# Routed experts: results stored by tile and gathered at the end, in place of an accumulating scatter

## The chip, the cores and the metric

The kernel runs on one core of one Trainium2 chip. The metric is the device time of one execution in microseconds (us); a profiled execution also has a span, the time from its first recorded instruction to its last. The engines are PE (TensorE, the matmuls), ACT (ScalarE), DVE (VectorE), POOL (GpSimd) and SP, which here only issues DMAs.

## The reference, cut to what matters

Two layers of cross attention and feed-forward run over 4 x 256 tokens of width 512. The change lies in the last piece, the routed experts of layer 1. `x` is the residual, `h` the normalised row of a token:

```python
scores  = sigmoid(h @ gate_w.T)                  # 16 experts
top, ix = the 4 best of (scores + bias)          # per token
w       = top / sum(top)
out     = x + shared(h) + sum over the 4 of  w[k] * expert[ix[k]](h)
expert  = (silu(h @ Wg.T) * (h @ Wu.T)) @ Wd.T   # inner width 256
```

## The kernel before

**Stages.** Attention of layer 0 (about 0 to 600 us, all batches unrolled), its feed-forward, attention of layer 1 (to about 3350 us), and then, in the last 570 us, the mixture of experts, which is what the change edits.

**The expert stage.** All 1024 token rows are normalised into `xrow` and ranked by the gate. POOL scatters every row four times, once for each of its experts, with 32 indirect DMAs (L993) to `xs_d` in DRAM. There each expert owns a stretch of tiles of 256 rows; `slot_i` holds, for each token and choice, the row that it went to. Meanwhile PE runs the shared expert, and DVE adds its result to `x_all`, the residual of all tokens in SBUF. A table worked out on the chip says which expert and which place each of the 31 tiles (`TILES`, the most that can be needed) has. Tiles that are not needed are computed all the same, on a spare place.

**A tile j.** SP loads its rows (`load_rows`, into `xg`) and the weights of its expert (`load_gu`, `load_d`, 512 KB for each of the three matrices, into one of two buffers `raw_e`). Weights are split into a high and a low part for three-pass matmuls: ACT writes the highs (`gu_highs`, `d_highs`), POOL the lows of the first two matrices (`gu_lows`, four pieces, L972), DVE those of the third (`d_lows`). PE transposes the rows (`rows_transposed`, L1582), multiplies in two halves (`up(j, 0)`, `up(j, 1)`) and a tile later multiplies back (`down(j-1)`). In PE's order a tile is: half up, transposes of the next tile, half up, down of the tile before. `up(j)` waits for the tile's four `gu_lows` pieces on POOL.

**What becomes of the result.** A row of a tile carries, behind its 512 numbers, its token number and its 16 expert weights (`ROW` = 529). DVE picks weight and token number out of it (`rows_weights`, L2487 to L2491), ACT copies the result out of PSUM times the weight (`weighted_rows`, into `y_sb`), and POOL adds it to `acc_d` in DRAM with an indirect DMA that accumulates (`accumulate`, L983), two for each tile. Each waits for the landing of the one before, since two tiles can hold the same token. `acc_d` starts as a copy of `x_all`, and at the end SP copies it to the output (L740). Rows of `xs_d` that no token fills were set to zero at the start of the kernel, by 33 DMAs (L616).

Of the kernel before, what the change touches and what calls it, by code (L numbers as in the profile page):

```python
# [5 lines left out]
F32 = mybir.dt.float32  # L6
# [35 lines left out]
ROW = D + 1 + E1  # L42
# [7 lines left out]
def xattn_ffn_kernel(nc, x, ctx_t, mask, wqd, wqk, wdkv, wvu, ag_t, base_t, base_b, lora_b, wk, wv, wq, wo,  # L50
                     norms, gate_t, gate_bias, wg, wu, wd, out, x_mid):
    with ExitStack() as ctx:
# [417 lines left out]
        dma_wgu = [sem(f"dma_wgu{i}") for i in range(2)]  # L470
        dma_wd = [sem(f"dma_wd{i}") for i in range(2)]
        dma_sc = sem("dma_sc")
        dma_xg = [sem(f"dma_xg{i}") for i in range(2)]
        dma_init = sem("dma_init")
        dma_acc = sem("dma_acc")
# [10 lines left out]
        dve_wt = sem("dve_wt")  # L486
# [27 lines left out]
        xrow = spare(xrow_at, TOK, ROW)  # L514
        small = {"at": -(-(xrow_at + TOK * ROW) // 8) * 8}

# [22 lines left out]
        y_sb = [take("f", QT, D, at=i * QT * D) for i in range(2)]  # L539
        xg_at = m_at + 2048  # L540
        xg = [take("f", QT, ROW, at=xg_at + i * QT * ROW) for i in range(2)]
        xnT_g = [take("f", KT, P, at=xg_at + i * 512) for i in range(2)]
        cmp1 = [take("f", TOK * E1 * E1, at=a) for a in (xg_at, TOK * D + E_R)]
        assert xg_at + 2 * QT * ROW <= const_at
        gate_sb = little(KT, E1)
        bias_sb = little(E1)
        sc, rank, sel, wraw, run, slots, pick_k = [little(TOK, E1) for _ in range(7)]
        wsum = little(TOK)
        tri128 = little(P)
        e_base, e_num, n_e, nt_e, first_e, end_e = [little(E1) for _ in range(6)]  # L550
# [3 lines left out]
        onehot = little(TILES, E1)  # L554
# [3 lines left out]
        w_pick = little(QT, E1)  # L558
        w_tile = little(4, QT)
        id_tile = little(4, QT)  # L560
        fill = take("f", ROW, at=raw_at)
        xs_d = nc.dram_tensor("xs_d", (SPARE_TILE + 2, QT, P, ROW), F32, kind="Internal").ap()
        acc_d = nc.dram_tensor("acc_d", (TOK * P + P, D), F32, kind="Internal").ap()
# [13 lines left out]
        def _(sp):  # L577
# [34 lines left out]
            sp.wait_ge(pool_fill, 2)  # L612
            rows_all = xs_d.rearrange("r q p c -> p (r q) c")
            fills = (SPARE_TILE + 2) * QT // 4
            for i in range(fills):
                sp.dma_start(rows_all[:, 4 * i:4 * i + 4, :], strided(fill, 0, (0, 4), (1, ROW))).then_inc(dma_fill, 16)  # L616
            sp.dma_start(acc_d[TOK * P:], x[0, 0]).then_inc(dma_fill, 16)
            sp.wait_ge(dma_fill, 16 * (fills + 1))
# [89 lines left out]

            def load_rows(j):
                r = sp.value_load(table[0:1, 1, j:j + 1].bitcast(I32), min_val=0, max_val=SPARE_TILE)  # L710
                sp.dma_start(xg[j % 2], xs_d.rearrange("r q p c -> r p q c")[r]).then_inc(dma_xg[j % 2], 16)

# [14 lines left out]
            sp.wait_ge(dve_dn, TOK + DN0)  # L727
            sp.dma_start(acc_d[0:TOK * P].rearrange("(t p) d -> p t d", p=P), x_all).then_inc(dma_init, 16)
            for j in range(2, TILES):
# [3 lines left out]
                sp.wait_ge(dve_wt, j - 1)  # L733
# [5 lines left out]
            sp.wait_ge(dma_acc, 16 * QT * TILES)  # L739
            sp.dma_start(out.rearrange("b t p d -> (b t p) d"), acc_d[0:TOK * P]).then_inc(dma_out, 16)  # L740
            sp.wait_ge(dma_out, 16)

        @block.gpsimd
        def _(pool):
# [86 lines left out]
            def ctx_low(i, high_n):  # L831
# [8 lines left out]
            pool.iota(fill[:, D:D + 1], pattern=[[0, 1]], base=TOK * P, channel_multiplier=1,  # L840
                      allow_small_or_imprecise_dtypes=True).then_inc(pool_fill, 1)
            pool.wait_ge(pool_fill, 2)
# [117 lines left out]
            number(e_num, [[1, E1]], 0, 0)  # L960
            number(tile_num, [[1, TILES]], 0, 0)
            number(xrow[:, :, D:D + 1], [[P, TOK]], 0, 1)
            pool.wait_ge(pool_num, 5)
# [11 lines left out]
            def accumulate(j, q):  # L975

                n = QT * j + q
                pool.wait_ge(act_ev, n + 1)
                if n:
                    pool.wait_ge(dma_acc, 16 * n)  # L980
                else:
                    pool.wait_ge(dma_init, 16)
                pool.indirect_dma_start(  # L983
                    out=acc_d, out_offset=bass.IndirectOffsetOnAxis(ap=id_tile[:, j % 4, q:q + 1].bitcast(U32), axis=0),
                    in_=y_sb[j % 2][:, q, :], in_offset=None, compute_op=ALU.add).then_inc(dma_acc, 16)

            gu_lows(0, range(4))
            pool.wait_ge(dve_cw, 1)
# [28 lines left out]
        def _(pe):  # L1017
# [536 lines left out]
            def positions():  # L1554

                pe.wait_ge(dve_sel, 1)
                pe.wait_ge(pool_num, 6)
# [14 lines left out]
            def rows_transposed(j):  # L1572

                pe.wait_ge(dma_xg[j % 2], 16 * (j // 2 + 1))
# [60 lines left out]
        def _(act):  # L1635
# [954 lines left out]
```

## Time and profile before

| | us |
|---|---|
| three runs | 3921.68, 3921.82, 3922.94 (median 3921.82) |
| the profiled execution | 3922.25 |
| its span | 3920.5 |
| last accumulating DMA issued | 3907.22 |
| the copy to the output issued | 3911.84 |

PE is busy for 93% of the span, POOL for 39%. Those are means over stages; the stage of the experts has a character of its own, and it is read by itself below. The mean granted TensorE clock is 0.97 of full speed, where 1.0 is 2.4 GHz and 0.5 is 1.2 GHz.

### The profile page before, as it was taken

Reading aid. Unit: us, or ns where it says so; the run is one execution under the profiler, and the core shown is the slowest. Engines: PE = TensorE matmul, PEld = TensorE weight load, DVE = VectorE, ACT = ScalarE, POOL = GpSimd, SP = SyncE. Lnnn points to the kernel's source line nnn. Section 1 sums busy time; section 2 is a strip of 40 time slices with the busy share of each in tenths; the row PEclk is TensorE's granted clock in tenths of the full one; section 3 lists DMA queues with packets and bytes.
Section 4 is the critical chain, followed back from the end, with each engine's and each line's share of the span. In section 5 each row is a group of like instructions: output and inputs, shape, how many; then the busy total and the mean of one; then the engine's idle time right before and its main releaser. Section 6 shows DMA issues by size and latency. Waiting matters only on the chain.

```text
span 3920.5 us, 76837 instructions
## 1 busy us (share of the span) xinstructions
PE 3631.3 (93%) x24444; PEld 3261.3 (83%) x24444; DVE 2481.0 (63%) x5052; ACT 2171.3 (55%) x5217; POOL 1542.8 (39%) x1962
## 2 busy tenths in 40 slices
PE   7999998999999999999999999999999999667775
PEld 5777775999999999999989999989999998657665
DVE  5666664666666666666666666666666666634453
ACT  4888893555555655555555555556555555244553
POOL 4778795222222422222342222233222222255554
PEclk9999999999999999999999999999999999788887
DMA  9600001111001111000121010111010110277775
GB/s 347 220 1 1 34 1 41 58 35 40 27 27 38 72 38 38 27 32 27 32 88 33 27 32 27 34 67 52 27 32 27 35 40 22 98 229 179 191 197 120
DMA packets 96218, 263.86 MB, mean 67 GB/s; under 512 B 11920, under 2 KB 11920, under 8 KB 95888
## 3 DMA queue, kind: packets, MB, share of 16 engines
q1 hardware_dynamic: 84576, 237.00, 18.4%
q0 software_dynamic: 11488, 24.93, 3.4%
q8 instruction: 82, 1.34, 0.1%
q14 instruction: 72, 0.59, 0.0%
HBM read 193.88 MB, written 70.37 MB: 67 GB/s over the span
## 4 chain that ended last, share of the span: by engine, by line
PE 78%; DMA 6%; DVE 5%; issue 5%; POOL 3%; ACT 2%; DVEq 0%; POOLq 0%; SPq 0%; ACTq 0%
PE ps L1010 52%; PE ps L1347 9%; DMA acc_d<-arena_f,spare 5%; DVE arena_r L2014 2%; PE ps L1090 2%; PE ps L1130 2%; PE ps L1111 2%; PE ps L1131 2%; PE ps L1125 1%; PE ps L1154 1%; PE ps L1449 1%; POOL xs_d L993 1%; ACT arena_r L1639 1%; PE ps L1268 1%; PE ps L1464 1%
## 5 line engine op out<-in xcount | busy, mean ns | idle before, releaser
L1010 PE MATMUL ps<-arena_r 128*128 128x256 f32 (+3 forms) x17364 | 2732.0, 310 | 139.3 <-POOL arena_r L972 99.4
L1010 PEld LDWEIGHTS ps<-arena_r 128*128 128x128 f32 (+1 forms) x17364 | 2386.4, 190 | 303.6 <-POOL arena_r L972 110.3
L1639 ACT ACTIVATE arena_r<-ps 128x512 fp32r<-128x512 f32 (+6 forms) x1608 | 738.2, 476 | 701.5 <-PE ps L1347 377.0
L2014 DVE TENSOR_TENSOR arena_r<-ps,arena_r 128x512 fp32r<-128x512 f32 (+4 forms) x1532 | 792.3, 530 | 485.7 <-ACT arena_r L1639 474.7
L2062 DVE CUSTOM_DVE_ANT_0 arena_f<-ps,arena_f 128x801 f32<-128x801 f32 (+1 forms) x512 | 523.4, 1022 | 259.3 <-PE ps L1010 237.1
L780 POOL CAST arena_r<-arena_f 128x512 fp32r<-128x512 f32 x196 | 121.0, 617 | 1124.6 <-PE ps L1010 962.5
L1347 PE MATMUL ps<-arena_f 128*128 128x128 f32 (+1 forms) x3328 | 505.4, 274 | 39.8 <-DVE arena_r L2014 21.3
L1773 ACT ACTIVATE arena_f<-arena_f 128x1601 f32<-128x1601 f32 x256 | 418.0, 1633 | 129.5 <-DVE arena_f L2066 129.2
L1639 ACT ACTIVATE arena_r<-arena_f 128x512 fp32r<-128x512 f32 (+1 forms) x749 | 386.8, 539 | 124.7 <-DVE arena_f L2506 84.3
L1347 PEld LDWEIGHTS ps<-arena_f 128*128 128x128 f32 (+1 forms) x3328 | 378.7, 140 | 59.4 <-DVE arena_r L2014 28.6
L2088 DVE TENSOR_REDUCE arena_f<-ps 128x1 f32<-128x800 f32 (+1 forms) x256 | 252.3, 991 | 157.4 <-PE ps L1090 154.3
L810 POOL TENSOR_TENSOR arena_r<-arena_f,arena_r 128x512 fp32r<-128x512 f32 x235 | 298.9, 1288 | 72.4 <-ACT arena_r L1639 71.9
L1826 ACT ACTIVATE arena_f<-ps 128x128 f32<-128x128 f32 (+1 forms) x416 | 115.8, 278 | 320.5 <-PE ps L1010 309.5
L2183 DVE SCALAR_TENSOR_TENSOR arena_f<-ps,arena_f 128x512 f32<-128x512 f32 x256 | 189.7, 748 | 85.4 <-PE ps L1010 85.4
L895 POOL TENSOR_TENSOR arena_f<-arena_f 128x1 f32<-128x1 f32 (+1 forms) x416 | 225.2, 541 | 34.6
L2014 DVE TENSOR_TENSOR arena_r<-arena_f,arena_r 128x256 fp32r<-128x256 f32 (+1 forms) x386 | 226.9, 601 | 15.7 <-ACT arena_r L1639 15.5
L892 POOL TENSOR_SCALAR arena_f<-arena_f 128x1 f32<-128x1 f32 (+1 forms) x416 | 79.4, 191 | 373.0 <-ACT arena_f L1826 370.2
L783 POOL TENSOR_TENSOR arena_r<-arena_f,arena_r 128x512 fp32r<-128x512 f32 x196 | 216.1, 1103 | 15.7
L972 POOL TENSOR_TENSOR arena_r<-arena_f,arena_r 128x512 fp32r<-128x512 f32 x128 | 192.1, 1768 | 14.2 <-ACT arena_r L1639 14.2
L1111 PE MATMUL ps<-arena_r 128*128 128x512 f32 (+1 forms) x416 | 191.5, 461 | 1.4 <-ACT arena_r L1639 0.9
L1680 ACT ACTIVATE arena_f<-ps 128x512 f32<-128x512 f32 (+1 forms) x278 | 165.1, 597 | 43.9 <-PE ps L1111 42.3
L1130 PE MATMUL ps<-arena_r 128*128 128x512 f32 x352 | 168.4, 478 | 4.1 <-POOL arena_r L810 3.0
(179 smaller groups left out, 3205.3 us busy)
## 6 DMA issues: line engine op xcount, KB each, us to landing
xs_d<-arena_f SPq DMA_DIRECT2D x33, 1058.0 KB, 16.1
arena_f<-in_wq SPq DMA_DIRECT2D x66, 512.0 KB, 3.6
arena_f<-in_wo SPq DMA_DIRECT2D x64, 512.0 KB, 3.6
spare<-in_ctx_t SPq DMA_DIRECT2D x32, 800.5 KB, 8.0
arena_f<-xs_d SPq DMA_DIRECT2D x31, 529.0 KB, 5.1
arena_f<-in_wg SPq DMA_DIRECT2D x32, 512.0 KB, 5.2
arena_f<-in_wu SPq DMA_DIRECT2D x32, 512.0 KB, 6.4
arena_f<-in_wd SPq DMA_DIRECT2D x32, 512.0 KB, 3.8
```

The lines of the kernel that those rows point to most:

```text
L783: return pool.tensor_tensor(dsts[1], src, raw(dsts[0]), ALU.subtract)
L810: pool.tensor_tensor(p_lo[i % 4], p_f[k % RING0], raw(p_hi[i % 4]), ALU.subtract).then_inc(pool_l0, 1)
L895: pool.tensor_tensor(rk[0:n, t:t + 1], mid[0:n, 0:1], half_exp[0:n, 0:1], ALU.pow).then_inc(pool_rk, 1)
L1010: ins = pe.matmul(dst, left[a], right[c], start=start and n == 0, stop=stop and n == len(parts) - 1)
L1111: pe.matmul(ps[0:n, T[k % 2], :], k0[p // PAIRS % 2][:, t * P:t * P + n], q0[p % 4], start=True, stop=True).then_inc(pe_st, 1)
L1130: pe.matmul(ps[:, Y, :], keys, p_hi[i % 4][0:n], start=t == 0, stop=False)
L1347: ins = pe.transpose(ps[0:n, plan.bank(("T", s)), c:c + P], probs[:, j % 2, q, t * P:t * P + n], ident)
L1639: return act.activation(dst, src, ACT.Copy, **kw)
L1773: act.activation(probs[:, j % 2, q, 0:NK], probs[:, j % 2, q, 0:NK], ACT.Exp, bias=negmax[:, j % 2, q:q + 1], accum_out=rowsum[:, j % GRP, ...
L2014: return dve.tensor_tensor(dst, src, raw(hi), ALU.subtract)
L2062: dve.tensor_tensor_reduce(dst, s_half(h, w), mask_sb[:, q, k0_:k0_ + w], 1.0, first, ALU.add, ALU.max, acc).then_inc(dve_s, 1)
L2088: dve.tensor_reduce(mneg[:, p % 2, n % 8:n % 8 + 1], s_half(h, HALVES[h][1]), AX_X, ALU.max, negate=True).then_inc(dve_mq, 1)
```

## The change

- **No accumulating DMA.** `accumulate`, `acc_d`, its first copy and the waits on them go. ACT copies a tile's result out of PSUM unweighted (`rows_out`), and SP stores it, 512 KB in one piece, to the tile's own place in `ys_d` (`store_rows`), four tiles later in SP's order.
- **At the end**, POOL issues 32 indirect gathers, one for each 128 tokens and choice, from `ys_d` to a ring of eight places in SBUF, by the same `slot_i` that scattered the rows. DVE multiplies each by its weight column and adds it to `x_all` in one instruction, and SP stores `x_all` in eight pieces to the output.
- **Weights** no longer travel with the rows: `ROW` falls from 529 to 512, `rows_weights` goes, and DVE works out the 32 weight columns `w_k` once, by 8 small instructions.
- **A second buffer is cleared:** `ys_d` gets its zeros by a copy of `xs_d`, 34 MB from DRAM to DRAM in four DMAs, which SP issues in the middle of layer 0.

```diff
@@ SP, in layer 0 @@
                 sp.wait_ge(pe_k0, 4 * (b - 1))
                 load_ctx(b)
+            for i in range(FILLS):
+                part = slice(i * (SPARE_TILE + 1) // FILLS, (i + 1) * (SPARE_TILE + 1) // FILLS)
+                sp.dma_start(ys_d[part], xs_d[part]).then_inc(dma_fill, 16)
             sp.wait_ge(pe_k0, 4 * B)
+            sp.wait_ge(dma_fill, 16 * (fills + FILLS))
@@ SP, experts @@
+            def store_rows(j):
+                r = place_of(j)
+                sp.wait_ge(act_ev, QT * (j + 1))
+                if j:
+                    sp.wait_ge(dma_ys[(j - 1) % 2], CTX0 + 16 * ((j - 1) // 2 + 1))
+                sp.dma_start(ys_d.rearrange("r q p c -> r p q c")[r], y_sb[j % 2]).then_inc(dma_ys[j % 2], 16)
...
-            sp.wait_ge(dve_dn, TOK + DN0)
-            sp.dma_start(acc_d[0:TOK * P].rearrange("(t p) d -> p t d", p=P), x_all).then_inc(dma_init, 16)
             for j in range(2, TILES):
...
-                sp.wait_ge(dve_wt, j - 1)
...
                 load_d(e, s)
-            sp.wait_ge(dma_acc, 16 * QT * TILES)
-            sp.dma_start(out.rearrange("b t p d -> (b t p) d"), acc_d[0:TOK * P]).then_inc(dma_out, 16)
-            sp.wait_ge(dma_out, 16)
+                if j >= 4:
+                    store_rows(j - 4)
+            for j in range(TILES - 4, TILES):
+                store_rows(j)
+            for t in range(TOK):
+                sp.wait_ge(dve_sum, WK + TOPK * (t + 1))
+                sp.dma_start(out[t // QT, t % QT], x_all[:, t, :]).then_inc(dma_out, 16)
@@ POOL @@
-            for j in range(TILES):
-                for q in range(QT):
-                    if j >= 2:
-                        accumulate(j - 2, q)
-                    if j + 1 < TILES:
-                        gu_lows(j + 2, range(2 * q, 2 * q + 2))
-            for j in range(TILES - 2, TILES):
-                for q in range(QT):
-                    accumulate(j, q)
+            for j in range(TILES - 1):
+                gu_lows(j + 2, range(4))
+            ys_rows = ys_d.rearrange("r q p c -> (r q p) c")
+            for i in range(2):
+                pool.wait_ge(dma_ys[i], CTX0 + 16 * ((TILES + 1 - i) // 2))
+            for t in range(TOK):
+                for k in range(TOPK):
+                    n = TOPK * t + k
+                    if n >= RING1:
+                        pool.wait_ge(dve_sum, WK + n - RING1 + 1)
+                    pool.indirect_dma_start(
+                        out=xrow[:, n % RING1, :], out_offset=None, in_=ys_rows,
+                        in_offset=bass.IndirectOffsetOnAxis(ap=slot_i[:, t, k:k + 1].bitcast(U32), axis=0),
+                    ).then_inc(dma_row[n % RING1], 16)
@@ ACT @@
-            def weighted_rows(j):
-                act.wait_ge(dve_wt, j + 1)
+            def rows_out(j):
                 if j == 0:
-                    act.wait_ge(dma_init, 16)
+                    act.wait_ge(dma_sc, 16 * TOK * TOPK)
                 if j >= 2:
-                    act.wait_ge(dma_acc, 16 * QT * (j - 1))
+                    act.wait_ge(dma_ys[j % 2], CTX0 + 16 * (j // 2))
                 for q in range(QT):
                     act.wait_ge(pe_dn, TOK + QT * j + q + 1)
-                    copy(y_sb[j % 2][:, q, :], ps[:, 6 + q, :], scale=w_tile[:, j % 4, q:q + 1]).then_inc(act_ev, 1)
+                    copy(y_sb[j % 2][:, q, :], ps[:, 6 + q, :]).then_inc(act_ev, 1)
@@ DVE @@
+            for k in range(TOPK):
+                link(b, dve.scalar_tensor_tensor(out=pick_k, in0=rank, scalar=float(k), in1=cw, op0=ALU.is_equal,
+                                                 op1=ALU.mult))
+                dve.tensor_reduce(strided(w_k[:, 0, :], k, (TOPK, TOK)), pick_k, AX_X, ALU.add).then_inc(dve_sum, 1)
...
+            for t in range(TOK):
+                for k in range(TOPK):
+                    n = TOPK * t + k
+                    dve.wait_ge(dma_row[n % RING1], 16 * (n // RING1 + 1))
+                    dve.wait_ge(dve_sum, WK + n)
+                    dve.scalar_tensor_tensor(out=x_all[:, t, :], in0=xrow[:, n % RING1, :],
+                                             scalar=w_k[:, t, k:k + 1], in1=x_all[:, t, :], op0=ALU.mult,
+                                             op1=ALU.add).then_inc(dve_sum, 1)
```

POOL's order before, from the last row scatter on (`spare_...` is a piece of SBUF, 8_94 the token numbers, `arena_r` and `arena_f` hold the weights' split and raw parts; brackets name the semaphores waited for):

```order
L993 DMA xs_d<-spare_4232_64,spare_32_91 16896x529 x31
L972 TENSOR_TENSOR arena_r<-arena_f,arena_r 128x512 [waits act_whg] x12
L983 DMA acc_d<-arena_f,spare_8_94 1152x512 [waits dma_init,act_ev]
L972 TENSOR_TENSOR arena_r<-arena_f,arena_r 128x512 [waits act_whg] x2
L983 DMA acc_d<-arena_f,spare_8_94 1152x512 [waits dma_acc,act_ev]
L972 TENSOR_TENSOR arena_r<-arena_f,arena_r 128x512 [waits act_whg] x2
L983 DMA acc_d<-arena_f,spare_8_94 1152x512 [waits dma_acc,act_ev]
```

POOL's order with the change, the same place to the end (4096_64 is `xrow`, 32_90 is `slot_i`):

```order
L988 DMA xs_d<-spare_4096_64,spare_32_90 16896x512 x31
L980 TENSOR_TENSOR arena_r<-arena_f,arena_r 128x512 [waits act_whg] x124
L1003 DMA spare_4096_64<-ys_d,spare_32_90 128x512 [waits dma_ctx0_3,dma_ctx0_2]
L1003 DMA spare_4096_64<-ys_d,spare_32_90 128x512 x7
L1003 DMA spare_4096_64<-ys_d,spare_32_90 128x512 [waits dve_sum] x24
```

Before, a DMA that waits for a landing stands between each two pieces of the weight split; now the 124 pieces follow each other with no wait but for ACT, and the gathers stand behind all of them.

SP's order of one tile of the loop before, from the load of its rows to the next tile's first read of the table (`TENSOR_LOAD`):

```order
L711 DMA arena_f<-xs_d 128x2x529
L700 ISA [waits pool_wl]
L700 DMA arena_f<-in_wg 128x1024
L701 DMA arena_f<-in_wu 128x1024
L704 DMA arena_f<-in_wd 128x1024 [waits dve_wl]
L707 TENSOR_LOAD spare_62_89
```

The same with the change (`dma_ctx0_2` and `dma_ctx0_3` count the stores):

```order
L715 DMA arena_f<-xs_d 128x2x512
L701 ISA [waits pool_wl]
L701 DMA arena_f<-in_wg 128x1024
L702 DMA arena_f<-in_wu 128x1024
L705 DMA arena_f<-in_wd 128x1024 [waits dve_wl]
L711 TENSOR_LOAD spare_62_88
L711 ISA x2
L722 ISA [waits dma_ctx0_2,act_ev]
L722 DMA ys_d<-spare_4096_64 128x2x512
L708 TENSOR_LOAD spare_62_88
```

A table read, two waits and the store now stand between the load of one tile's third matrix and the next tile's rows and weights.

## Rows read from the trace of the kernel before

**Rows 1.** Windows of the expert stage: us, busy by engine (instructions), PEclk, DMA share, GB/s.

```profile
3462.00:3484.00 22.00, 21.52 (x150) 20.59 (x151) 10.93 (x22) 12.14 (x26) 10.06 (x9) 0.89 0.85 305
3484.00:3876.00 392.00, 293.32 (x1881) 271.15 (x1879) 193.31 (x305) 188.67 (x390) 231.73 (x168) 0.87 0.72 185
```

**Rows 2.** The chain that ended last, one turn: start us, us, what.

```profile
3542.04 9.47 DMA acc_d<-arena_f,spare
...
3552.24 1.55 POOL acc_d L983
3553.79 2.53 POOL arena_r L972 x2
3556.37 5.49 PE ps L1010 x24
```

**Rows 3.** Waits, 3484 to 3912 us: us in total, times, longest.

```profile
POOL acc_d L983 <- DMA acc_d<-arena_f,spare: 125.9, 45, 6.9
...
PE ps L1010 <- POOL arena_r L972: 98.9, 22, 8.7
```

**Rows 4.** Line L983: count, ns min/median/max, first and last start.

```profile
L983 POOL DMA_INDIRECT acc_d<-arena_f,spare x62: 1540/1551/2057, 3484.0 to 3907.2; - x62
```

**Rows 5.** Timeline of PE, two places: start, us, what, count, [idle before].

```profile
3474.59 5.86 PE L1010 MATMUL ps<-arena_r 128*128 128x256 f32 x36
3480.93 3.11 PE L1010 MATMUL ps<-arena_r 128*128 128x256 f32 x24 [0.48 <-POOL arena_r L972]
...
3675.15 1.07 PE L1582 MATMUL ps<-arena_f 128*128 128x128 f32 x8
...
3684.55 1.03 PE L1582 MATMUL ps<-arena_f 128*128 128x128 f32 x8
```

**Rows 6.** Timeline of POOL: the last row scatter, then four gu_lows.

```profile
3450.66 0.96 POOL L993 DMA_INDIRECT xs_d<-spare,spare  x1 [0.30 <-issue]
3451.64 4.91 POOL L972 TENSOR_TENSOR arena_r<-arena_f,arena_r 128x512 fp32r<-128x512 f32 x4
```

**Rows 7.** SP's issues of one tile, timeline.

```profile
3569.14 0.33 SPq L704 DMA_DIRECT2D arena_f<-in_wd  x1
...
3571.87 0.38 SPq L701 DMA_DIRECT2D arena_f<-in_wu  x1
```

**Rows 8.** DMA issues of the whole run: count, KB each, median us to landing.

```profile
arena_f<-in_wu SPq DMA_DIRECT2D x32, 512.0 KB, 6.4
...
x_mid<-arena_f SPq DMA_DIRECT2D x7, 512.0 KB, 2.8
...
out_x<-acc_d SPq DMA_DIRECT2D x1, 8.3
```

**Rows 9.** Timeline: DVE against POOL's weight split, and against its scatters.

```profile
3507.08 4.93 DVE L2014 TENSOR_TENSOR arena_r<-arena_f,arena_r 128x256 fp32r<-128x256 f32 x3
3507.42 3.08 POOL L972 TENSOR_TENSOR arena_r<-arena_f,arena_r 128x512 fp32r<-128x512 f32 x2
...
3417.24 1.29 DVE L2014 TENSOR_TENSOR arena_r<-arena_f,arena_r 128x512 fp32r<-128x512 f32 x2
...
3417.81 0.96 POOL L993 DMA_INDIRECT xs_d<-spare,spare  x1 [0.30 <-issue]
```

**Rows 10.** Line L993: landing of the 32 row scatters.

```profile
DMA to landing us min/median/max: 2.8/3.1/7.9
```

**Rows 11.** Timeline: ACT copying a result out, and SP's last issue.

```profile
3886.68 0.69 ACT L1639 ACTIVATE arena_f<-ps,spare 128x512 f32<-128x512 f32 x1 [0.59 <-PE ps L1010]
...
3911.84 0.56 SPq L740 DMA_DIRECT2D out_x<-acc_d  x1
```

**Rows 12.** Costliest groups: count, busy us, mean ns, idle before.

```profile
L2183 DVE SCALAR_TENSOR_TENSOR arena_f<-ps,arena_f 128x512 f32<-128x512 f32 x256 | 189.7, 748 | 85.4 <-PE ps L1010 85.4
```

**Rows 13.** SP's issues in layer 0, timeline, around the new copy's place.

```profile
172.64 1.95 SPq L592 DMA_DIRECT2D spare<-in_ctx_t  x4
...
451.65 2.14 SPq L630 DMA_DIRECT2D spare<-in_ctx_t  x4
```

More of the change, by code:

```diff
@@ L41 @@
 SPARE_TILE = E1 * CAP
-ROW = D + 1 + E1
+RING1 = 8
+FILLS = 4
+WK = TOPK
 SHARED = 4
@@ L469, in xattn_ffn_kernel @@
         dma_fill = sem("dma_fill")
-        dma_wgu = [sem(f"dma_wgu{i}") for i in range(2)]
-        dma_wd = [sem(f"dma_wd{i}") for i in range(2)]
+        dma_wgu, dma_wd = dma_wqk[0:2], dma_wqk[2:4]
+        WQK0, CTX0 = 32, B // 2 * 16
         dma_sc = sem("dma_sc")
-        dma_xg = [sem(f"dma_xg{i}") for i in range(2)]
-        dma_init = sem("dma_init")
-        dma_acc = sem("dma_acc")
+        dma_xg, dma_ys = dma_ctx[0][0:2], dma_ctx[0][2:4]
+        dma_row = [sem(f"dma_row{i}") for i in range(RING1)]
         pool_fill = sem("pool_fill")
@@ L513, in xattn_ffn_kernel @@
         xrow_at = zt_at + 8 * S
-        xrow = spare(xrow_at, TOK, ROW)
-        small = {"at": -(-(xrow_at + TOK * ROW) // 8) * 8}
+        xrow = spare(xrow_at, TOK, D)
+        y_sb = [xrow[:, i * QT:(i + 1) * QT, :] for i in range(2)]
+        small = {"at": -(-(xrow_at + TOK * D) // 8) * 8}
         def little(*dims):
@@ L538, in xattn_ffn_kernel @@
         zf = take("f", 2, 512, at=m_at + 1024)
-        y_sb = [take("f", QT, D, at=i * QT * D) for i in range(2)]
         xg_at = m_at + 2048
-        xg = [take("f", QT, ROW, at=xg_at + i * QT * ROW) for i in range(2)]
+        xg = [take("f", QT, D, at=xg_at + i * QT * D) for i in range(2)]
         xnT_g = [take("f", KT, P, at=xg_at + i * 512) for i in range(2)]
         cmp1 = [take("f", TOK * E1 * E1, at=a) for a in (xg_at, TOK * D + E_R)]
-        assert xg_at + 2 * QT * ROW <= const_at
+        assert xg_at + 2 * QT * D <= const_at
         gate_sb = little(KT, E1)
         bias_sb = little(E1)
-        sc, rank, sel, wraw, run, slots, pick_k = [little(TOK, E1) for _ in range(7)]
+        sc, rank, sel, wraw, run, slots, pick_k, cw = [little(TOK, E1) for _ in range(8)]
         wsum = little(TOK)
         tri128 = little(P)
-        e_base, e_num, n_e, nt_e, first_e, end_e = [little(E1) for _ in range(6)]
+        e_base, n_e, nt_e, first_e, end_e = [little(E1) for _ in range(5)]
         sums_e = little(E1, E1)
@@ L557, in xattn_ffn_kernel @@
         slot_i = little(TOK, TOPK)
[L558 to L563, printed above, removed]
+        w_k = little(TOK, TOPK)
+        fill = take("f", D, at=raw_at)
+        xs_d = nc.dram_tensor("xs_d", (SPARE_TILE + 2, QT, P, D), F32, kind="Internal").ap()
+        ys_d = nc.dram_tensor("ys_d", (SPARE_TILE + 1, QT, P, D), F32, kind="Internal").ap()
         CONSTS = 12
@@ L615, in _ @@
             for i in range(fills):
[L616 to L618 removed]
+                sp.dma_start(rows_all[:, 4 * i:4 * i + 4, :], strided(fill, 0, (0, 4), (1, D))).then_inc(dma_fill, 16)
+            sp.wait_ge(dma_fill, 16 * fills)
             sp.dma_start(kv_part(1), wk[0]).then_inc(dma_raw[1], 16)
@@ L973, in gu_lows @@
                                        ALU.subtract).then_inc(pool_wl, 1)
[L975 to L985, printed above, removed]
             gu_lows(0, range(4))
-            pool.wait_ge(dve_cw, 1)
             pool.wait_ge(dve_slot, 1)
```

49 lines of the change are left out of this document (18 added, 31 removed).

## The prediction

> **What bounds the kernel now.** I read the windows of the expert stage first [rows 1]. In its first 22 us, before any result is added to DRAM, PE is busy 21.52 of 22 us. In the 392 us after that it is busy 293 of 392, POOL 232, and the granted clock is 0.87 of the 2.4 GHz level. No engine fills that stretch, so some wait does. The chain of waits names it [rows 2]: an accumulating DMA (9.47 us, part of it spent behind a weight split on POOL), then POOL issuing the next (1.55), then two pieces of the split (2.53), and only then PE's next half tile, at 5.49 us for 24 matmuls that take 3.11 where PE has not paused [rows 5]. The table of waits says the same in sums [rows 3]: POOL waits 126 us for accumulating DMAs, and PE waits 99 us for POOL's split. So the weights are late because POOL stands in line behind landings, although the split itself is short: four pieces take 4.91 us [rows 6].
>
> The pace follows from the line of the accumulating DMA alone [rows 4]: 62 of them start between 3484.0 and 3907.2 us, a step of 423.2 / 61 = 6.94 us, and two make a tile, 13.9 us.
>
> **What a tile costs without them.** From one tile's transposes to the next, with PE never idle between, is 3684.55 - 3675.15 = 9.40 us [rows 5]. That is the least that a tile can take, and I take it for all 28 tiles from the third to the last but one, if nothing else paces them. What could:
>
> - POOL: 4.91 us of 9.40. The split starts when ACT writes the first high, about 1.2 us into PE's tile (ACT copies a result of 0.69 us first [rows 11]) and ends near 6.7. PE wants it at 9.4.
> - DMA: three matrices, rows and the store are 5 x 512 KB = 2.62 MB a tile. The first window moved 305 GB/s at a share of 0.85 [rows 1], so about 359 at full use: 7.3 us. At the rate of the long window, 185 / 0.72 = 257 GB/s, it is 10.2 us, which is over 9.40; but that window holds the accumulating DMAs, and the one without them is the nearer row.
> - SP: it loads tile j's third matrix when DVE has split an older one, some 8.6 us into a PE tile (DVE can't start that before POOL's split ends near 6.7, and three operations follow, 4.93 us of which about 3 were such waiting [rows 9]). From there to the issue of the next weights is 2.7 us [rows 7]; the new table read and store add about 1.0 (an estimate: 0.38 for an issue, the rest for half of the two reads in those 2.7). Landing takes 6.4 [rows 8]. So weights land at 8.6 + 3.7 + 6.4 = 18.7 us and are wanted two tiles later at 2 x 9.4 + 1.2 = 20.0. It holds, with 1.3 us to spare.
> - The store itself: ACT writes a result to one of two buffers. The store of tile j - 2 is issued some 9.6 us into tile j and lands about 3 to 6 us later; ACT wants the buffer at the end of tile j + 1, 18 us in. What stands behind that wait on ACT, the highs of the next weights, isn't held.
>
> **The sum, in time of the profiled execution.** The start of the stage stays: the eight small DVE operations that come ahead of the shared expert's products lie under the 32 scatters that POOL issues meanwhile, 32 x 1.26 = 40 us [rows 6]; a microsecond or two of them in the open would be their price without that cover.
>
> 1. The third tile starts at 3480.93 less the 0.48 that PE waited for POOL [rows 5]: 3480.45.
> 2. 28 tiles x 9.40 = 263.2: 3743.65.
> 3. The last tile up, and the two last downs: 9.4 + half of 5.86 [rows 5] = 12.3: 3756.0.
> 4. ACT copies the last result out, 0.69 and 0.2 of handing over [rows 11]: 3756.9.
> 5. Its store waits for the one before, which is three us old by then, and lands in 2.8 like the stores of 512 KB to x_mid [rows 8], with 0.4 for waking: 3760.1. All this lies in the open, and so does what follows, since all gathers stand behind the last store.
> 6. 32 gathers. The trace has no gather. The nearest row is the scatter of 128 rows of the same size by the same kind of index [rows 6]: 0.96 + 0.30 between two, 1.26 us. Above it lies the accumulating DMA, 1.55 + 0.30 = 1.85 [rows 4]. I take 1.26 since a gather, like the scatter, adds nothing. 31 x 1.26 = 39.1, and the landing of the last, 3.1 [rows 10]: 3802.3. The ring doesn't hold them: eight steps are 10 us, a landing and DVE's part 4.
> 7. DVE's multiply and add of 128 x 512: 0.75 [rows 12]. Its others run between the gathers.
> 8. The last eighth of the output, 256 KB: at most the 2.8 of a store of twice that [rows 8], and 0.2: 3806.1. The span ended 0.4 after the last landing (3911.84 + 8.3 = 3920.1 [rows 8, 11], of 3920.5): 3806.5.
>
> That is 114 us under 3920.5. The execution's own time lies 1.75 above its span, so 3808.2; the median of the runs lies 0.4 below that of the profiled one. I say **3808**.
>
> Booked at nothing: the copy of 34 MB in layer 0. SP issues it behind the loads of 172.64 us and next has something to do at 451.65 [rows 13]. At the rate of the one DRAM to DRAM copy of the trace (2.1 MB in 8.3 us [rows 8], 253 GB/s) it takes 135 of those 277 us. Without that cover, below 123 GB/s, the context for layer 1 would be loaded late, and that load would be in the open only when layer 0 is over, near 600 us.
>
> **A rule that speaks against the gathers.** DVE's multiply and add reads two operands from SBUF while POOL issues the next gather. In the trace, DVE operations of this kind that met POOL's split took 4.93 us for three [rows 9]; beside POOL's scatter, two of them ran 1.29 us and the scatter took its usual 0.96 [rows 9]. So by these rows the gathers keep 1.26.
> The Trainium skill, page "SBUF — State Buffer", section "Who interferes with whom", says that a VectorE instruction with two SBUF inputs and a GpSimd instruction that reads SBUF shut each other out for a whole instruction. The first pair of rows agrees with that; the second shows no sign of it for an indirect DMA. If it held there, it would be the second rival below.
>
> **The rivals.**
>
> - *Loads pace the tiles.* The spare 1.3 us of SP's chain is thin, and weights that come later than that hold ACT, POOL and PE in turn. At the long window's rate a tile takes 10.2 us, 28 x 0.8 = 22 more: 3830. Landings 3 us later than the 6.4 make it (18.7 + 3 - 1.2) / 2 = 10.25, the same. For it: DMA share is 0.72 to 0.85 already. Against: the accumulating traffic goes. 18%.
> - *Gathers are stretched.* Each waits out DVE's 0.75: 2.01 us, 31 x 0.75 = 23 more, 3831; as dear as the accumulating issue, 1.85, 3826. 15%.
> - *Slower than before.* A gather doesn't overlap the next: each waits for the one before, as the accumulating ones did, at their step of 6.94 [rows 4]: 31 x 5.68 = 176 more, 3984. The point is 1.26 + 114 / 31 = 4.9 us a gather. Against it: nothing in the order of POOL waits before the ninth, and the scatters went out every 1.26 us with landings of 3.1, so three were under way at once. 3%.
> - *The change frees nothing,* because the split was late for another reason, the weights' DMA. The waits give POOL's lateness to the accumulating DMAs in 126 us of POOL's idle time [rows 3]; and PE ran without a pause before they began [rows 1]. 2%, near 3920.
>
> **How the numbers follow.** The forecast has 60%; its own range is 3798 (the gathers at 0.96, the stores landing a little sooner) to 3820. The two middle rivals reach to about 3835, both together to 3853. For 8 in 10 I take 3796 to 3842. What a measurement of this kernel can tell from no change is about 0.2%, 8 us. Faster by more than that: 60 + 18 + 15 and 2 for what I haven't thought of, 95%; within it 2%; slower 3%.
>
> **What would show it.** In the changed kernel, PE's transposes should follow each other at 9.4 to 9.6 us from the third tile on, with a clock of 1.00 and no wait for POOL's split over a microsecond. If loads pace them, ACT's first high waits for the weights' DMA in most tiles. After the last store, POOL's gathers should start 1.26 us apart, and the last output DMA should be issued some 46 us after the last store is. SP's load at 451 us should not move. I'm wrong if tiles take over 10 us, if gathers take over 1.5, or if layer 1 starts later.

## The result, and the profile after

| | us |
|---|---|
| before, four runs on this chip | 3921.68 to 3923.35, median 3922.38 |
| after, four runs | 3803.53 to 3810.93, median 3806.19 |
| ratio | 0.9705, 95% interval 0.9688 to 0.9722 |
| after, profiled execution and its span | 3807.0 and 3805.3 |

The change saves 116 us. The forecast was 3808, and the time lies inside its range.

Windows of the expert stage, the columns as in [rows 1]: two up to the last full tile, then the gathers.

```profile
3462.00:3484.00 22.00, 21.68 (x170) 20.99 (x170) 13.55 (x21) 16.60 (x36) 15.37 (x12) 0.99 0.69 243
3484.00:3745.00 261.00, 261.00 (x1895) 247.25 (x1895) 136.11 (x224) 186.89 (x386) 136.62 (x109) 1.00 0.79 272
...
3765.00:3805.00 40.00, 0.00 (x0) 0.00 (x0) 20.43 (x27) 0.00 (x0) 26.54 (x25) 0.50 0.72 219
```

PE is now busy for the whole 261 us, at a granted clock of 1.00, where it was busy for three quarters of its 392 at 0.87. In the last window it has nothing to do. What shows the pace is PE's timeline, at line L1583, the transposes of a tile's rows (the third, two in the middle, the last):

```profile
3470.68 1.04 PE L1583 MATMUL ps<-arena_f 128*128 128x128 f32 x8
...
3601.83 1.04 PE L1583 MATMUL ps<-arena_f 128*128 128x128 f32 x8
...
3611.20 1.04 PE L1583 MATMUL ps<-arena_f 128*128 128x128 f32 x8
...
3732.97 1.04 PE L1583 MATMUL ps<-arena_f 128*128 128x128 f32 x8
```

28 tiles take 262.29 us, 9.37 each, and any two neighbours in the middle show the same 9.37. The table of waits from 3480 to 3745 us has these as its first and its last row, where [rows 3] had POOL and PE waiting:

```profile
POOL arena_r L980 <- ACT arena_r L1640: 119.6, 28, 4.7
...
ACT arena_r L1640 <- DMA arena_f<-in_wu: 0.2, 1, 0.2
```

PE waits for POOL's split no more. POOL itself waits, for ACT's highs; and ACT waits for the weights' DMA once, 0.2 us.

The tail, in the timeline behind the last tile (last copy out of PSUM, first gathers, four events in the middle, the last gather and the last multiply-add):

```profile
3750.88 0.60 ACT L1640 ACTIVATE spare<-ps 128x512 f32<-128x512 f32 x1 [0.70 <-PE ps L1011]
3754.93 0.99 POOL L1003 DMA_INDIRECT spare<-ys_d,spare  x1 [18.41 <-DMA ys_d<-spare]
3756.23 0.96 POOL L1003 DMA_INDIRECT spare<-ys_d,spare  x1 [0.30 <-issue]
...
3765.52 0.75 DVE L2522 SCALAR_TENSOR_TENSOR arena_f<-spare,spare,arena_f 128x512 f32<-128x512 f32 x1 [0.89 <-DMA spare<-ys_d,spare]
3765.76 1.33 POOL L1003 DMA_INDIRECT spare<-ys_d,spare  x1 [0.31 <-issue]
3767.38 0.75 DVE L2522 SCALAR_TENSOR_TENSOR arena_f<-spare,spare,arena_f 128x512 f32<-128x512 f32 x1 [1.11 <-DMA spare<-ys_d,spare]
3767.39 0.95 POOL L1003 DMA_INDIRECT spare<-ys_d,spare  x1 [0.30 <-issue]
...
3797.39 1.46 POOL L1003 DMA_INDIRECT spare<-ys_d,spare  x1 [0.30 <-DVE arena_f L2522]
...
3802.07 0.75 DVE L2522 SCALAR_TENSOR_TENSOR arena_f<-spare,spare,arena_f 128x512 f32<-128x512 f32 x1 [0.84 <-DMA spare<-ys_d,spare]
```

31 steps in 42.46 us make 1.37 a gather. The first two steps are the expected 1.26 to 1.30, while DVE has nothing to do yet. The line of the gathers gives their durations in ns (least, median, most) and, in its last row, their landing:

```profile
L1003 POOL DMA_INDIRECT spare<-ys_d,spare x32: 942/952/1472, 3754.9 to 3797.4; - x32
...
DMA to landing us min/median/max: 3.3/3.9/4.7
```

SP's waits in layer 0 show where the copy of 34 MB went:

```profile
SPq L631 <- PE ps L1155: 166.3, 1, 166.3
SPq L629 <- DMA ys_d<-xs_d: 107.6, 1, 107.6
```

After 107.6 us of waiting for the copy, SP still waits 166.3 for PE before its next load, which starts at 450.10 against 451.65 [rows 13]. The copy is hidden with room to spare.

Put together from the two traces: between the transposes of the fourth tile and of the last the change saves 382.87 - 252.91 = 130.0 us, and it is 3.8 early at the fourth. But from the last tile's transposes to the end of the span it takes 72.3 us, where the kernel before took 53.8: the gathers give 18.6 us back.

### The profile page after: what moved, and what is told of

It reads as the page before. It is cut to its first block, busy times and chain, and to the rows that moved or that the text cites. A ratio compares the mean times of both kernels' runs of the same rounds, so it can differ in the third digit from the quotient of the medians.

```text
span 3805.3 us, 76891 instructions
## 1 busy us (share of the span) xinstructions
PE 3591.1 (94%) x24444; PEld 3230.7 (85%) x24444; DVE 2450.4 (64%) x4998; ACT 2170.5 (57%) x5217; POOL 1479.0 (39%) x1929
## 4 chain that ended last, share of the span: by engine, by line
PE 86%; issue 4%; DVE 4%; POOL 3%; ACT 1%; DMA 1%; DVEq 0%; SPq 0%; POOLq 0%; ACTq 0%
PE ps L1011 59%; PE ps L1348 9%; PE ps L1131 2%; PE ps L1112 2%; PE ps L1091 2%; PE ps L1132 2%; PE ps L1126 1%; PE ps L1155 1%; PE ps L1450 1%; DVE arena_r L2014 1%; POOL xs_d L988 1%; PE ps L1465 1%; PE ps L1269 1%; ACT arena_r L1640 1%; DVE arena_f L2062 1%
## 5 line engine op out<-in xcount | busy, mean ns | idle before, releaser
L1011 PE MATMUL ps<-arena_r 128*128 128x256 f32 (+3 forms) x17364 | 2696.5, 308 | 42.0 <-DVE arena_r L2014 15.4
L1011 PEld LDWEIGHTS ps<-arena_r 128*128 128x128 f32 (+1 forms) x17364 | 2360.2, 188 | 198.2 <-DVE arena_r L2014 23.3
L823 POOL TENSOR_TENSOR arena_r<-arena_f,arena_r 128x512 fp32r<-128x512 f32 x235 | 298.9, 1288 | 73.9 <-ACT arena_r L1640 73.4
L796 POOL TENSOR_TENSOR arena_r<-arena_f,arena_r 128x512 fp32r<-128x512 f32 x196 | 216.1, 1102 | 15.7
L980 POOL TENSOR_TENSOR arena_r<-arena_f,arena_r 128x512 fp32r<-128x512 f32 x128 | 162.0, 1296 | 130.1 <-ACT arena_r L1640 130.1
L2014 DVE TENSOR_TENSOR arena_r<-arena_f,arena_r 128x256 fp32r<-128x256 f32 (+1 forms) x386 | 202.5, 537 | 15.7 <-ACT arena_r L1640 15.5
```

The costliest lines, as they stand in the source:

```text
L796: return pool.tensor_tensor(dsts[1], src, raw(dsts[0]), ALU.subtract)
L823: pool.tensor_tensor(p_lo[i % 4], p_f[k % RING0], raw(p_hi[i % 4]), ALU.subtract).then_inc(pool_l0, 1)
L1011: ins = pe.matmul(dst, left[a], right[c], start=start and n == 0, stop=stop and n == len(parts) - 1)
L2014: return dve.tensor_tensor(dst, src, raw(hi), ALU.subtract)
```

## The experiments

On the chip of e1 to e4 the kernel before took 3926.97 us, on that of e5 to e8 3924.97, so that differences of two or three microseconds to the 3806.19 above say nothing; where such matter, the traces are compared. The pace of a tile is read in each trace from the start of its transposes, in the fourth tile and in the last, 27 tiles apart; the clock is the mean granted clock between the two:

| kernel | fourth, us | last, us | a tile | clock | median time |
|---|---|---|---|---|---|
| before | 3483.88 | 3866.75 | 14.18 | 0.87 | 3922.38 |
| e3, before with the split first | 3482.57 | 3886.70 | 14.97 | 0.84 | 3949.45 |
| e4, before with rows of their own | 3481.12 | 3792.12 | 11.52 | 0.94 | 3830.81 |
| e5, both | 3483.30 | 3768.60 | 10.57 | 1.00 | 3804.45 |
| after | 3480.06 | 3732.97 | 9.37 | 1.00 | 3806.19 |
| e6, after with two stores | 3479.09 | 3744.43 | 9.83 | 0.99 | 3820.30 |
| e7, after with two passes | 3478.05 | 3722.42 | 9.05 | 0.92 | 3791.61 |
| e8, after with rows scattered back | 3480.20 | 3733.10 | 9.37 | 1.00 | 3790.23 |

In the kernels with a clock below 1.00 PE's own work takes longer as well: 24 matmuls 5.49 us before [rows 2], for 3.11 [rows 5]. So a part of what a wait costs comes by the clock; no run parts the two.

The theory was the prediction's: the landing of one accumulating DMA after another, with the split in line behind it on POOL, made the tile; without them PE alone does. The rivals to tell apart were which part of that line counts (landing, order, issue, traffic), and whether PE or the weights' way bounds the changed kernel.

**e3: before, the split ahead of both accumulating DMAs.**

```diff
             for j in range(TILES):
+                if j + 1 < TILES:
+                    gu_lows(j + 2, range(4))
                 for q in range(QT):
                     if j >= 2:
                         accumulate(j - 2, q)
-                    if j + 1 < TILES:
-                        gu_lows(j + 2, range(2 * q, 2 * q + 2))
```

> The kernel before, with one change: POOL does all four pieces of a tile's weight split ahead of the two accumulating DMAs, not two and two. Theory (the two landings in a row set the pace whatever POOL does between): a tile costs the split, 4.9, two issues of 1.05 and one landing of 5.1, 12.1 us in place of 13.8, and the time is about 3870. Rival (the split's place behind the landings is all that costs): a tile falls below 10.5 us and the time below 3825.

Measured: 3949.45 us, ratio 1.0056 (1.0036 to 1.0076). Slower, by half a percent; neither theory had that. The timeline of POOL, with one row of DVE:

```profile
3586.45 1.55 POOL L983 DMA_INDIRECT acc_d<-arena_f,spare  x1 [4.18 <-DMA acc_d<-arena_f,spare]
...
3595.34 0.19 DVE L2487 TENSOR_TENSOR spare<-arena_f,spare 128x32 f32<-128x32 f32 x1 [7.33 <-DMA acc_d<-arena_f,spare]
...
3595.98 1.55 POOL L983 DMA_INDIRECT acc_d<-arena_f,spare  x1 [2.93 <-DMA acc_d<-arena_f,spare]
...
3601.36 1.55 POOL L983 DMA_INDIRECT acc_d<-arena_f,spare  x1 [3.82 <-DMA acc_d<-arena_f,spare]
```

Each accumulating DMA still waits for the landing of the one before: 9.5 us for the one that is issued just behind the loads of the next rows and weights (SP issues those at 3585.06 to 3586.06), 5.4 for the other, together 14.9 a tile. The split no longer stands behind them, but DVE does: it waits 7.33 us for a landing before it may pick the next token numbers, and with it the lows of the transposed rows that PE needs. So the series of landings is by itself longer than a whole tile of before, 14.18, and it makes little difference which engine stands behind it. The split's place on POOL was where the series showed, not what made it.

**e4: before, the accumulating DMAs each to rows of their own.** They need not wait for each other then. The new buffer gets its zeros by 31 copies in layer 0, and ACT and DVE wait for the DMAs of the tile that had the same place before, no longer for all.

```diff
-                if n:
-                    pool.wait_ge(dma_acc, 16 * n)
-                else:
+                if not n:
                     pool.wait_ge(dma_init, 16)
                 pool.indirect_dma_start(
-                    out=acc_d, out_offset=bass.IndirectOffsetOnAxis(ap=id_tile[:, j % 4, q:q + 1].bitcast(U32), axis=0),
-                    in_=y_sb[j % 2][:, q, :], in_offset=None, compute_op=ALU.add).then_inc(dma_acc, 16)
+                    out=own_d, out_offset=bass.IndirectOffsetOnAxis(ap=own_i[:, n:n + 1].bitcast(U32), axis=0),
+                    in_=y_sb[j % 2][:, q, :], in_offset=None,
+                    compute_op=ALU.add).then_inc(dma_accs[j % 2 * QT + q], 16)
```

> The kernel before, whose accumulating DMAs add each to rows of their own in another buffer, with no wait for the landing of the one before; the routed experts' results are so left out of the output. As many accumulating DMAs, of the same size. Theory (the waiting for landings is what costs): tiles run at 9.4 to 9.8 us, PE's pace, and the time is about 3785. Rival (the accumulating traffic itself slows the weights' loads, or its issue of 1.55 us fills POOL): tiles take 10.5 us or more, and the time is 3820 or more.

Measured: 3830.81 us, ratio 0.9754 (0.9734 to 0.9773), with 11.52 us a tile: on the far side of the 3820. The landings are off the path; POOL's timeline over one tile, with two rows of DVE and one of ACT, shows what stays:

```profile
3584.88 1.55 POOL L992 DMA_INDIRECT own_d<-arena_f,spare  x1 [3.13 <-ACT arena_f L1649]
...
3585.91 3.10 POOL L983 TENSOR_TENSOR arena_r<-arena_f,arena_r 128x512 fp32r<-128x512 f32 x2
...
3589.17 1.56 POOL L992 DMA_INDIRECT own_d<-arena_f,spare  x1 [0.17 <-issue]
...
3590.20 3.05 POOL L983 TENSOR_TENSOR arena_r<-arena_f,arena_r 128x512 fp32r<-128x512 f32 x2
3590.47 4.28 DVE L2025 TENSOR_TENSOR arena_r<-arena_f,arena_r 128x256 fp32r<-128x256 f32 x3
...
3594.68 0.41 DVE L2518 TENSOR_TENSOR arena_f<-arena_f,ps 128x256 f32<-128x256 f32 x1
...
3595.44 1.25 ACT L1649 ACTIVATE arena_f<-ps,spare 128x512 f32<-128x512 f32 x2
...
3596.39 1.55 POOL L992 DMA_INDIRECT own_d<-arena_f,spare  x1 [3.13 <-ACT arena_f L1649]
```

It is a ring without slack: two issues and four pieces, 8.4 us on POOL from 3584.88 to 3593.25, then 3.13 until the next issue may start. In these DVE ends its lows, of which three take 4.28 us beside POOL's pieces (1.62 in e5, at 3584.71, beside a DMA's issue), and its product; behind that, in ACT's order, stands the copy of the result on which the issue waits. So the split stands behind an issue that waits for a result, and the result behind operations that the split holds up. What the order on POOL is worth in this, e5 tells.

**e5: both.** The edit of e3 in the kernel of e4.

> The kernel before with both halves of its queue undone: the accumulating DMAs go to rows of their own and wait only for their own buffer (the routed results are left out of the output, as in the own-rows run), and all four split pieces stand ahead of them on GpSimd. In the own-rows run a tile takes (3792.12 - 3481.12)/27 = 11.52 us, against 9.37 in the changed kernel, and the matmuls wait for GpSimd's pieces there. Theory: what is left of the loop in that run is the two accumulating issues of 1.55 us ahead of the pieces, so with the pieces first the tile falls to 9.4 and the time by 28 x 2.1 = 60 us, 3830.8 to about 3771. Rival: what is left is the accumulating DMAs' own load on the DMA rings (landing 7.2 us at the median, DMA share 0.86), so the tile stays above 11 and the time at 3815 or more.

Measured: 3804.45 us, ratio 0.9693 (0.9675 to 0.9710); 10.57 us a tile, between the two theories. The order was worth 0.95 us a tile, 26 in all. The rest is a wait that neither theory had. Waits from 3480 to 3745 us, and the place in DVE's timeline:

```profile
DVE spare L2499 <- DMA own_d<-arena_f,spare: 47.5, 24, 2.8
```

```profile
3582.73 0.57 DVE L2499 TENSOR_TENSOR spare<-arena_f,spare 128x32 f32<-128x32 f32 x1 [2.34 <-DMA own_d<-arena_f,spare]
```

DVE waits in 24 tiles, 2.0 us each, for the accumulating DMAs of the tile four before, before it overwrites that tile's token numbers, and the lows of PE's rows come after that, as in e3. In e4 and e5 no DMA reads these numbers any more; the wait is left over from the kernel before, so that landings are not quite off the path here. So of the 4.81 us that the change takes off a tile, the kernels before it lose 2.66 with the landings in series (before to e4), 0.95 with the order on POOL (to e5), and 1.20 go with that wait and whatever else the indirect adds cost (to after); no run parts these. The shares hold for this order of steps: the split's place alone gained nothing (e3). That e5 with its slower tiles matches the change's time is the tail: 35.6 us from its last transposes to the end of its span, for the change's 72.3.

**e1: after, without gathers and multiply-adds.** The output is `x_all` as it stands.

```diff
-            for t in range(TOK):
-                for k in range(TOPK):
...
-                    pool.indirect_dma_start(
...
+            pool.sem_inc(dma_row[0], 16)
```

> Leaves out the 32 gathers and the 32 multiply-adds behind them; the output is the residual with the shared expert, stored after the last tile is stored. Theory (the whole tail lies in the open): the time falls by the gathers' 42.5 us, the last landing of 4.7 and one DVE operation of 0.75, about 48 us, to 3758. Rival (part of the tail lies under the last tiles or under the output's stores): it falls by less than 40, to 3766 or more.

Measured: 3764.37 us, ratio 0.9585 (0.9566 to 0.9604), between the numbers. The gathers cost 3806.19 - 3764.37 = 42 us net. The 6 us over the expected 3758 are mostly the output, whose eight stores here are issued all together,

```profile
3754.91 4.48 SPq L753 DMA_DIRECT2D out_x<-arena_f  x8
```

and the span ends at 3762.7, 7.8 us on; with gathers it ends 2.5 us behind the last multiply-add (3802.82), since seven of the eight are hidden.

**e2: after, DVE's add reads one operand from PSUM.** ACT multiplies a gathered row by its weight into PSUM, DVE adds that to the residual.

```diff
+                copy(ps[:, n % 4, :], xrow[:, n % RING1, :], scale=w_k[:, t, k:k + 1]).then_inc(act_lg, 1)
...
-                    dve.scalar_tensor_tensor(out=x_all[:, t, :], in0=xrow[:, n % RING1, :],
-                                             scalar=w_k[:, t, k:k + 1], in1=x_all[:, t, :], op0=ALU.mult,
-                                             op1=ALU.add).then_inc(dve_sum, 1)
+                    dve.tensor_tensor(x_all[:, t, :], x_all[:, t, :], ps[:, n % 4, :], ALU.add).then_inc(dve_sum, 1)
```

> ACT multiplies each gathered row by its weight into PSUM, and DVE adds from there, so that no DVE operation of the tail reads two operands from SBUF. Theory (a DVE operation with two SBUF operands holds up the gather that POOL begins meanwhile): the step between gathers falls from 1.37 to 1.26 us, none of POOL's issues is longer than 1.1, and the time falls by about 3 us, to 3803. Rival (1.37 is what a gather costs): the step stays at 1.37.

Measured: 3803.19 us (3801.11 to 3805.22), ratio 0.9682 (0.9666 to 0.9698). The times overlap those of the changed kernel; the line of the gathers is plain:

```profile
L1003 POOL DMA_INDIRECT spare<-ys_d,spare x32: 942/943/994, 3756.4 to 3795.2; - x32
```

(3795.2 - 3756.4) / 31 = 1.25 us a gather, and none over 0.99, where some took 1.47. So it is DVE's instruction with two operands in SBUF that stretches a gather's issue.

**e6: after, every result stored twice.**

```diff
...
-                sp.dma_start(ys_d.rearrange("r q p c -> r p q c")[r], y_sb[j % 2]).then_inc(dma_ys[j % 2], 16)
+                for dst in (ys_d, ys2_d):
+                    sp.dma_start(dst.rearrange("r q p c -> r p q c")[r], y_sb[j % 2]).then_inc(dma_ys[j % 2], 16)
```

> The changed kernel with every tile's result stored a second time, to a copy that nobody reads: one more DMA issue of 512 KB a tile on SyncE ahead of the next tile's loads. The read of the table and the store put about 1.9 us on SyncE's way to the up projection's weights in the changed kernel. Theory A (the weights land just as ScalarE asks for them, with at most 0.3 us to spare): the second store, by about 0.6 us of issue and 512 KB of traffic, lengthens the tile to about 10.1, and the time by 28 x 0.7 = 20 us, 3806 to about 3827. Theory B (1.3 us to spare, as the prediction's chain had it, TensorE is the bound): the tile stays at 9.4 to 9.5 and the time under 3812.

Measured: 3820.30 us, ratio 0.9733 (0.9715 to 0.9751), 9.83 us a tile: between A and B, nearer to A. Waits from 3480 to 3745 us:

```profile
ACT arena_r L1642 <- DMA arena_f<-in_wu: 26.3, 20, 3.8
...
PEld ps L1013 <- POOL arena_r L982: 12.5, 10, 2.7
PE ps L1013 <- POOL arena_r L982: 8.5, 7, 2.2
```

Most tiles still take 9.37, and ten take more. ACT is late for want of weights in 20 tiles, 1.3 us each, so the spare time that the prediction gave this chain is used up by one more issue and 512 KB. But PE loses only 27 x (9.83 - 9.37) = 12.4 us: its matmuls wait 8.5 us for POOL's split, and the other 4 go into matmuls that take longer, at a clock of 0.99. Behind ACT's wait there is a second margin, which the prediction had left out.

**e7: after, with two passes of three in the experts' matmuls.**

```diff
-                                      [v[:, k, :] for v in xt_hl[j % 2]], THREE, k == 0, k == KT - 1)
+                                      [v[:, k, :] for v in xt_hl[j % 2]], THREE[:2], k == 0, k == KT - 1)
...
-                                      [dn_w((j + 1) % 2, part)[:, it, :] for part in range(2)], THREE, it == 0,
+                                      [dn_w((j + 1) % 2, part)[:, it, :] for part in range(2)], THREE[:2], it == 0,
```

> The changed kernel with two of the three passes in the experts' matmuls; the pass of the left high part with the right low part is left out, so the results are coarser. TensorE's work in a tile falls from 9.37 us to 1.04 + 4 passes' worth of six, about 6.7 us. Theory: the weights' way (the release of the raw tiles by the splits, SyncE's issues, the landing) is only just shorter than TensorE's and bounds the tile at about 8.9 us, so the time falls only by 28 x 0.45 = 13 us to about 3793. Rival: TensorE alone is the bound with room behind it, the tile falls to about 6.7 us and the time to about 3730.

Measured: 3791.61 us (3787.25 and 3795.97), ratio 0.9660 (0.9642 to 0.9677), 9.05 us a tile, near the theory's numbers. Of the third of PE's products that is gone almost nothing comes back, since PE now waits for POOL's split in 26 tiles. Waits from 3480 to 3745 us, and two of POOL's splits:

```profile
ACT arena_r L1640 <- DVE arena_f L2499: 67.4, 30, 2.4
...
PE ps L1011 <- POOL arena_r L980: 45.8, 26, 3.2
...
ACT arena_r L1640 <- DMA arena_f<-in_wu: 7.9, 14, 1.2
```

```profile
3597.49 5.19 POOL L980 TENSOR_TENSOR arena_r<-arena_f,arena_r 128x512 fp32r<-128x512 f32 x4 [3.84 <-ACT arena_r L1640]
...
3606.19 5.23 POOL L980 TENSOR_TENSOR arena_r<-arena_f,arena_r 128x512 fp32r<-128x512 f32 x4 [3.50 <-ACT arena_r L1640]
```

The mechanism is only in part the theory's. The loads hold ACT in 14 tiles, 7.9 us in all. Mostly ACT waits for DVE's product, which stands behind lows that POOL's split holds up, as in e4; and the next split waits for ACT. Where no load was late this ring took 8.70 us from one split to the next (3597.49 to 3606.19). Ring and loads together make 9.05 us a tile, with PE at a clock of 0.92: less work on PE gains only 0.32 of 9.37. The change stopped where the bounds nearly meet.

**e8: after, the rows scattered back instead of gathered.** POOL stores each tile's rows, behind the split, with two plain indirect DMAs to the place of their token and choice; at the end SP loads the four rows of every token in 8 pieces of 1 MB. The rows carry their numbers again (`ROW` = 528), and DVE picks them.

```diff
             for j in range(TILES - 1):
-                gu_lows(j + 2, range(4))
...
+            def rows_back(j):
+                pool.wait_ge(dve_wt, j + 1)
+                for q in range(QT):
+                    pool.wait_ge(act_ev, QT * j + q + 1)
...
+                        out=y_d, out_offset=bass.IndirectOffsetOnAxis(ap=id_tile[:, j % 4, q:q + 1].bitcast(U32), axis=0),
+                        in_=y_sb[j % 2][:, q, :], in_offset=None).then_inc(dma_out_rows[j % 2 * QT + q], 16)
+
+            for j in range(TILES):
+                if j + 1 < TILES:
+                    gu_lows(j + 2, range(4))
+                if j >= 2:
+                    rows_back(j - 2)
...
+            for t in range(TOK):
+                sp.dma_start(back[t], y_d[t * P * TOPK:(t + 1) * P * TOPK].rearrange("(p k) d -> p k d", k=TOPK)
+                             ).then_inc(dma_back[t], 16)
```

> The changed kernel with the gathers turned round: GpSimd, behind the split pieces, scatters every tile's rows by plain indirect DMA to places in token order while the tiles still run, and behind the last tile the four rows of each token come back by 8 loads of 1 MB. No fill of the result rows, no store on SyncE. Theory: GpSimd has room for two more issues a tile (four pieces at 1.30 and two issues at 1.26 make 7.7 of 9.37 us), so the tile stays at 9.4; the tail becomes the landing of the last scatter (2.7), 8.4 MB at the 305 GB/s of the loads in rows 1 (27.5 us), four multiply-adds (3.0) and the output (3.0), about 36 behind the last copy where it is now 54: about 3788, between 3783 and 3797. Rival: the scatters or the picking of ids on VectorE lengthen the tile to 10 or more, and the time is 3806 or more.

Measured: 3790.23 us (3789.70 to 3790.41, five runs), ratio 0.9656 (0.9643 to 0.9669). It beats both kernels, the changed one by 16 us. The tile stays at 9.37, so plain indirect DMAs cost nothing where no split, and no late landing ahead of PE's work, stands behind them. The tail's timeline:

```profile
3752.35 0.96 POOL L1001 DMA_INDIRECT y_d<-spare,spare  x1 [0.31 <-issue]
3755.12 4.00 SPq L749 DMA_DIRECT2D spare<-y_d  x8
3760.11 25.64 DVE L2546 SCALAR_TENSOR_TENSOR arena_f<-spare,spare,arena_f 128x512 f32<-128x512 f32 x32 [12.82 <-DMA spare<-y_d]
```

From the last copy (end 3751.61) to the end of the span (3788.2) it is 36.6 us, as forecast, but not for the reason given: DVE runs its 32 multiply-adds without a pause, 0.80 each, and is the bound. The loads are done before it, as their line says:

```profile
L749 SPq DMA_DIRECT2D spare<-y_d x8: 332/442/653, 3755.1 to 3758.6; - x8
...
DMA to landing us min/median/max: 4.9/11.9/19.5
```

The last issue, at 3758.6, has landed 19.5 us on, at 3778.1, at the latest.

## Why the prediction was right, and where it was off

- **The bound and its removal.** Right: the waits on accumulating DMAs were the tile, and without them PE sets it. That the split stands behind the landings was only half the mechanism; e3 shows that the landings in series are as long by themselves, and that DVE stands behind them too. The forecast of the tile didn't hang on that, since it took PE's own pace.
- **Step 1, the start of the third tile.** Forecast 3480.45. By the transposes of that tile (3470.68 against 3473.80 before) it came 3.1 us early. The change did little there: SP's last store to `x_mid`, ahead of the stage, was already issued at 3352.97 against 3355.90, and over the ten kernels that were profiled it lies anywhere from 3352.97 to 3355.98.
- **Steps 2 to 5, to the last result stored.** 28 x 9.37 in place of 28 x 9.40, 0.9 us less; the end behind it, about 1.1 less; the copy and the store as said. The first gather started at 3754.93 where 3760.1 was forecast.
- **Step 6, the gathers: mis-sized.** 31 x 1.26 + 3.1 = 42.2 was forecast; it took 42.46 + 4.66 = 47.1. The last landing has 1.6 of the 5.0 us that were missing, the step 3.4. The step of 1.26 leaned on [rows 9], where a scatter's issue beside two operations of DVE kept its 0.96. But that scatter started 0.57 us after the first of them, about 0.1 before its end, so the row couldn't show what was asked of it. Others of the trace before could, each the operation of DVE and the scatter that started inside it, first with two operands in SBUF, then with one of them in PSUM:

```profile
3412.05 0.68 DVE L2437 TENSOR_TENSOR spare<-spare,spare 128x496 f32<-128x496 f32 x1
3412.24 1.33 POOL L993 DMA_INDIRECT xs_d<-spare,spare  x1 [0.30 <-issue]
...
3436.46 0.69 DVE L2480 TENSOR_TENSOR arena_f<-arena_f,ps 128x512 f32<-128x512 f32 x1 [0.67 <-PE ps L1010]
3436.75 0.96 POOL L993 DMA_INDIRECT xs_d<-spare,spare  x1 [0.30 <-issue]
```

  The Trainium skill, page "SBUF — State Buffer", section "Who interferes with whom", says that a VectorE instruction with two SBUF inputs contends with a GpSimd instruction that reads SBUF, and calls the lock exclusive. The trace agrees for gathers that start well inside a multiply-add: all 13 whose issue took over 1.0 us started 0.10 to 0.52 us behind the start of one and ended 0.82 us behind its end (at 3765.76: 1.33, at most 1.47, for 0.95). Where both started together (3767.39) the issue kept its 0.95, and e2 takes the effect away. So a gather waits only for what is left of the multiply-add, and many meet none: 0.11 us a gather on the mean, not the 0.75 of the rival.
- **The sum.** 5.2 us too late before the gathers and 5.0 too short in them; 1.0 less at the very end. That the span of 3805.3 is so near to 3806.5 is luck: the steps are off by more, and their errors cancel.
- **Rival: loads pace the tiles.** Not here: ACT waited 0.2 us. But the margin was counted wrongly on both sides. SP's part is longer than its estimate of 2.7 + 1.0, as SP's timeline over a tile shows:

```profile
3606.91 0.33 SPq L705 DMA_DIRECT2D arena_f<-in_wd  x1
3608.04 0.41 SPq L722 DMA_DIRECT2D ys_d<-spare  x1
...
3611.50 0.39 SPq L702 DMA_DIRECT2D arena_f<-in_wu  x1
```

  4.59 us from the third matrix to the next up projection's weights, 1.9 more than the 2.73 of [rows 7], for 1.0. Landings of 5.7 us at the median, for 6.4, pay for a part of it. e6 and e7 measure what is left: next to nothing before ACT waits, and 0.32 us a tile that less work on PE gains.
- **Rival: a gather that waits for the one before.** No: they land 3.9 us after issue and go out every 1.37, so three are under way.
- **Booked at nothing.** The copy of 34 MB: hidden, 107.6 us of SP's time with 166.3 to spare, for 135 forecast (141 at the forecast's rate, for 4 x 8704 KB are 35.7 million bytes). DVE's eight small operations: no sign of them in the start.

## What to carry to other kernels

When landings stand in series on the path, moving other work ahead of them helps nobody (e3, slower); take away what makes them a series, here two tiles that may write one row. Then look at which in-order queue an operation stands in, and what is behind it: indirect DMAs ahead of the split cost 0.95 us a tile more than behind it (e4, e5), and plain ones behind it, with no late landing in front of DVE's work, cost nothing (e8). Price the new bound with the next one beside it: 9.37 against the 9.05 of e7 says that less work on PE would gain little in the loop, and the next gain was in the tail (e8, 16 us). And before one row is held against a rule, look where in time its two operations overlap, and at the other rows of the same line: the median of the scatters' issues was 0.96 us, the longest 1.33.

## What the runs showed of the hardware

- An indirect DMA's issue on GpSimd, 0.95 us alone, took up to 1.47 when it started inside a VectorE instruction with two operands in SBUF, and ended 0.82 us behind that; it took at most 0.99 when one of them was in PSUM (e2).
- Accumulating indirect DMAs of 128 rows issue in 1.55 us, plain ones in 0.96. The accumulating ones landed in 7.2 us at the median in e4 and 5.6 in e5; the plain scatters of e8, which stand behind the split as those of e5 do, in 4.4.
- Copying 4 x 8704 KB from DRAM to DRAM took 110.2 us from the first issue (173.58) to the end of SP's wait, 323 GB/s, against the 253 of the 2.1 MB copy that the prediction used. Eight loads of 1 MB came in at 365 GB/s or more (8.39 MB from 3755.12 to 3778.1).
